# Context scores of the second batch ahead of the context outputs of the first, in an eight-core Mamba and attention kernel

## The edit

On TensorE the score tiles 4 and 5 go ahead of the last value-output product, tile 6 ahead of the first output half of batch 0 and tile 7 ahead of its second; the transposes of batch 1, the mean and the variance of batch 0 are placed anew. ScalarE copies both halves of the value-output products 2 and 3, and VectorE neither. VectorE takes the residual of batch 0 after score tile 7 and the sums of tile 6, and its centring after the sums of tile 7. The waits count the copies anew.

```diff
--- before.py
+++ after.py
@@ -930,6 +930,14 @@
 
             return n // CG, n % CG // QT, n % QT
 
+        def vw_act(r):
+
+            return 7 + r + max(r - 1, 0)
+
+        def vw_dve(r):
+
+            return 3 + min(r, 1)
+
         def gate_bank(b, two):
 
             return bO[two] if b == 0 else (bR, bW)[two]
@@ -1083,8 +1091,8 @@
                     pe.wait_ge(ctx_dve, 2)
                 else:
 
-                    pe.wait_ge(ctx_act, 6 + r)
-                    pe.wait_ge(ctx_dve, 2 + r)
+                    pe.wait_ge(ctx_act, vw_act(r - 1))
+                    pe.wait_ge(ctx_dve, vw_dve(r - 1))
                 for i in range(HALF):
                     for e in range(2):
                         lo, p2 = e * DH, part * HALF + i
@@ -1120,8 +1128,8 @@
             def coutput(b, part):
 
                 pe.wait_ge(ct_evac, b * CG + part * QT + QT)
-                pe.wait_ge(ctx_act, 6 + 2 * b + part + 1)
-                pe.wait_ge(ctx_dve, 2 + 2 * b + part + 1)
+                pe.wait_ge(ctx_act, vw_act(2 * b + part))
+                pe.wait_ge(ctx_dve, vw_dve(2 * b + part))
                 if part == 0:
 
                     if b == 0:
@@ -1145,8 +1153,8 @@
                     pe.wait_ge(xn_ready, ln(2, b) + 1)
                     if b == 0:
 
-                        pe.wait_ge(ctx_act, 10)
-                        pe.wait_ge(ctx_dve, 6)
+                        pe.wait_ge(ctx_act, vw_act(3))
+                        pe.wait_ge(ctx_dve, vw_dve(3))
                 elif b > 0:
 
                     pe.wait_ge(co_evac, B)
@@ -1232,22 +1240,22 @@
             ctransposes(1)
             context_vw(2)
             ctransposes(2)
-            context_vw(3)
-            coutput(0, 0)
-            ctransposes(3)
             cscores(4)
             cscores(5)
+            context_vw(3)
+            ctransposes(3)
+            cscores(6)
+            coutput(0, 0)
+            cscores(7)
             coutput(0, 1)
-            cscores(6)
+            ctransposes(4)
             mean(2, 0)
-            ctransposes(4)
-            cscores(7)
+            ctransposes(5)
             variance(2, 0)
-            ctransposes(5)
             ctransposes(6)
             coutput(1, 0)
+            ctransposes(7)
             pe.wait_ge(ff_in, 16 * len(load[1]))
-            ctransposes(7)
             gate(0, 0)
             coutput(1, 1)
             gate(0, 1)
@@ -1315,6 +1323,9 @@
                 act.wait_ge(ctx_done, 7 + r)
                 nc.scalar.activation(VW[0:DH, r // 2, r % 2 * HALF:(r % 2 + 1) * HALF, :].rearrange("p a d -> p (a d)"),
                                      bO[0][0:DH, :], ACT.Copy).then_inc(ctx_act, 1)
+                if r >= 2:
+                    nc.scalar.activation(VW[DH:P, r // 2, r % 2 * HALF:(r % 2 + 1) * HALF, :].rearrange("p a d -> p (a d)"),
+                                         bO[1][DH:P, :], ACT.Copy).then_inc(ctx_act, 1)
 
             def cexponentials(n):
                 act.wait_ge(csub_done, n + 1)
@@ -1371,17 +1382,18 @@
             cprobs_out(1)
             vw_out(2)
             cprobs_out(2)
+            cexponentials(4)
             vw_out(3)
             cprobs_out(3)
-            cexponentials(4)
             cexponentials(5)
             cexponentials(6)
+            cexponentials(7)
+            cprobs_out(4)
             square(2, 0)
-            cprobs_out(4)
-            cexponentials(7)
+            cprobs_out(5)
             deviation(2, 0)
-            for n in range(5, NC):
-                cprobs_out(n)
+            cprobs_out(6)
+            cprobs_out(7)
             square(2, 1)
             deviation(2, 1)
             nc.scalar.preload_act_table_set("gelu_and_others")
@@ -1516,18 +1528,16 @@
             sums(3)
             vw_out(1)
             scale_shift(1, 1)
-            vw_out(2)
-            vw_out(3)
             subtract_max(4)
             subtract_max(5)
-            residual(0, co_half, 2, V_BO + 1, co_evac)
             sums(4)
             subtract_max(6)
-            centre(2, 0)
             sums(5)
             subtract_max(7)
             sums(6)
+            residual(0, co_half, 2, V_BO + 1, co_evac)
             sums(7)
+            centre(2, 0)
             scale_shift(2, 0)
             residual(1, co_half, 4, V_BO + 1, co_evac)
             centre(2, 1)
```

## The program it belongs to

```python
def _attn(xq, xc, Wq, Wk, Wv, Wo, bo):        # 16 heads of 64
    q = (xq @ Wq).reshape(B, N, HEADS, D_HEAD)
    k = (xc @ Wk).reshape(B, S, HEADS, D_HEAD)
    v = (xc @ Wv).reshape(B, S, HEADS, D_HEAD)
    scores = jnp.einsum('bnhd,bshd->bhns', q, k) * D_HEAD ** (-0.5)
    attn = jax.nn.softmax(scores, axis=-1)
    out = jnp.einsum('bhns,bshd->bnhd', attn, v).reshape(B, N, HEADS * D_HEAD)
    return out @ Wo + bo
...
x = _L0_xattn_ref(x, ctx_768, ...)            # four Mamba layers, keeps 256 rows of width 128
x = _attn(_ln(x, g1, b1), _ln(x, g1, b1), Wq1, Wk1, Wv1, Wo1, bo1) + x
x = _attn(_ln(x, g2, b2), context, Wq2, Wk2, Wv2, Wo2, bo2) + x      # context is [64, 96] per batch
x = _geglu_ff(_ln(x, g3, b3), Wp, bp, Wf, bf) + x
```

## Baseline

| | |
|---|---|
| time, median of 3 runs | 431.62 us |
| the profiled execution's own time | 432.51 us |
| its span on the slowest core (core 4) | 430.7 us |
| spans of the 8 cores | 426.8 to 430.7 us |
| TensorE matmul busy | 374.8 us (87%) |
| VectorE busy | 342.1 us (79%) |
| ScalarE busy | 273.7 us (64%) |
| GpSimd busy | 297.3 us (69%) |
| mean granted TensorE clock, core 4 | 0.972 |

### Its profile

One profiled execution on the slowest core, in us unless ns is written; L12 is line 12 of the kernel. 1 busy time (PEld: TensorE's weight loads), 2 busy tenths in 40 slices (PEclk: granted clock), 3 DMA queues, 4 the chain that ended last, 5 costly groups with the idle time before them and its releaser, 6 DMA issues. The chain is left out here.

```text
span 430.7 us, 5291 instructions; the slowest of 8 cores (426.8 to 430.7 us)
## 1 busy us (share of the span) xinstructions
PE 374.8 (87%) x1646; PEld 248.0 (58%) x1646; DVE 342.1 (79%) x375; ACT 273.7 (64%) x632; POOL 297.3 (69%) x192
## 2 busy tenths in 40 slices
PE   8737998998998998988998976996999989888696
PEld 3424565565565565545665664864666657556375
DVE  1179989999999999989999999944657665575914
ACT  3498499498598598579489586452664557325423
POOL 0289899999999999999999999652434344311300
PEclk9976999999999999999999998999999999999989
DMA  5577197299399694592373491006100000000000
GB/s 152 147 191 207 43 253 214 56 200 312 81 240 288 226 264 99 140 265 88 86 270 87 133 257 54 2 0 200 46 0 2 0 2 2 0 2 0 1 2 24
DMA packets 21923, 49.91 MB, mean 116 GB/s; under 512 B 3044, under 2 KB 11080, under 8 KB 21896
## 3 DMA queue, kind: packets, MB, share of 16 engines
q1 hardware_dynamic: 21896, 49.58, 41.9%
HBM read 48.98 MB, written 0.59 MB: 115 GB/s over the span
## 5 line engine op out<-in xcount | busy, mean ns | idle before, releaser
L295 POOL TENSOR_TENSOR hs<-hs,Cb 128x960 f32<-128x960 f32 (+1 forms) x96 | 181.2, 1929 | 11.9 <-DVE hs L584 9.6
L753 PE MATMUL psY<-hs,eye 128*128 128x320 f32 (+1 forms) x512 | 142.0, 427 | 1.6 <-POOL hs L295 1.6
L584 DVE TENSOR_TENSOR_SCAN hs<-dA,psB 128x960 f32<-128x960 f32 (+1 forms) x72 | 130.3, 1836 | 0.6 <-ACT dA L434 0.6
L753 PEld LDWEIGHTS psY<-hs,eye 128*128 128x128 f32 x512 | 97.9, 193 | 40.9 <-POOL hs L295 4.8
L434 ACT ACTIVATE dA<-dt,A 128x319 f32<-128x319 f32 x184 | 86.3, 546 | 0.0
L564 DVE TENSOR_TENSOR psB<-Bb,psV 128x960 f32<-128x960 f32 (+1 forms) x70 | 67.6, 994 | 0.1
L959 POOL TENSOR_TENSOR pr<-pr,rinv 128x512 f32<-128x512 f32 x32 | 33.4, 1044 | 47.6 <-DVE rinv L1428 47.5
L283 POOL TENSOR_TENSOR dB<-Bb,dtu 128x960 f32<-128x960 f32 x24 | 53.8, 2242 | 0.0
L584 DVE TENSOR_TENSOR_SCAN hs<-psB,dB 128x960 f32<-128x960 f32 x24 | 51.5, 2148 | 2.1 <-issue 1.7
L1294 ACT ACTIVATE pr<-at_S,nmax 128x256 f32<-128x256 f32 x64 | 29.7, 473 | 19.4 <-DVE nmax L1422 19.4
L701 PE MATMUL psP<-xn,big 128*128 128x320 f32 x128 | 36.3, 436 | 6.4 <-issue 4.3
(11 more groups left out here) (188 smaller groups left out, 528.2 us busy)
## 6 DMA issues: line engine op xcount, KB each, us to landing
Bb<-bc_rows SPq DMA_DIRECT2D x38, 480.0 KB, 7.2
Cb<-bc_rows SPq DMA_DIRECT2D x30, 480.0 KB, 12.5
Cb<-bc_rows SPq DMA_DIRECT2D x10, 384.0 KB, 9.2
big<-in_cw SPq DMA_DIRECT2D x4, 512.0 KB, 8.5
Bb<-bc_rows SPq DMA_DIRECT2D x7, 160.0 KB, 8.9
wq<-in_wq SPq DMA_DIRECT2D x2, 512.0 KB, 10.2
wo<-in_wo SPq DMA_DIRECT2D x2, 512.0 KB, 12.3
Cb<-bc_rows SPq DMA_DIRECT2D x6, 160.0 KB, 13.4
```

Source lines behind the costliest of these rows:

```text
L295: nc.gpsimd.tensor_tensor(hs[:, r, 0:n, t0:], hs[:, r, 0:n, t0:], Cb[:, U % 2, n0:n0 + n, t0:], ALU.mult).then_inc(z_done, 1)
L584: nc.vector.tensor_tensor_scan(hs[:, (U * NP + i) % HRING, 0:n].rearrange("p n t -> p (n t)"), decays, drive, 0.0, ALU.mult, ALU.add).then ...
L753: last = nc.tensor.matmul(psY[:, t0:T], eye[:], hs[:, (U * NP + i) % HRING, m, t0:], start=False, stop=(n0 + m == NS - 1))
```

## Timing with the edit

The edit saved 0.7% of the run time.

The changed kernel takes 428.23 us (median; runs from 427.57 to 429.62) against 431.4 us (430.44 to 431.82, five runs now, where 431.62 was the median of three): 3.2 us less, ratio 0.993 with a 95% interval of 0.9905 to 0.9955, that is 1.9 to 4.1 us. The forecast was 427.3 us in a range of 425.8 to 429.8. Executions in which the cores of a die had a lower mean clock and took over 10 us longer are left out of every time here, and the one trace of such an execution (of the kernel before with the short filling) is used only for a stretch in which all its cores had the full clock.

What follows compares the result with a forecast made beforehand. No engine is full; a chain through TensorE's program order, with waits on other engines, bounds the part. 5.9 us idle or slow less 1.4 us new waits gives 4.5, kept as 4.3: 431.6 - 4.3 = 427.3 us, range 425.8 to 429.8.

Steps and rivals of the forecast that it cites:

- The waits that go away: TensorE's idle waits of 0.69, 1.34, 0.52 and 1.97 us around batch 1's softmax, 4.5 us, would be mostly covered.
- The new waits: Batch 0's residual behind four score tiles on VectorE: mean waits 0.6 to 0.7 us, variance 0.7 to 0.8, 1.4 in all.
- The moved copies: ScalarE gets two more value-output copies of about 0.6 us, in time in which it is idle.
- The clock: Granted clock drops to mean 0.76 from 406 us, slowing one transposes' set and one output half: 1.4 us, counted as recovered.
- The sum: From gate-side chain: 5.9 us idle or slow time less 1.4 us new waits, 4.5 us; 4.3 kept for small latencies.
- The way to the other side: Late residual delays batch 0's layer norm: 5.4 us waits plus 1.4 us clock drop replace 5.9, 432.5 us; slower: 0.05.

Runs made afterwards that it cites:

- the short filling: Kernel before plus unused TensorE matmuls, two ahead of the transposes of tile 4 and four ahead of those of tile 6; one run, 432.05 us.
- a filling that was too long: Kernel before plus unused TensorE matmuls, four ahead of the transposes of tile 4 and seven ahead of those of tile 6; ratio 1.0007.

## Review

### Why the prediction was right, and which term was mis-sized

The main cause of the gain is the new order: VectorE gets the four score tiles of the second batch some 4 us earlier and idles only 0.23 us among them, and TensorE's waits behind them shrink from 4.52 to 1.06 us. Measured from the first context score to the end of the last output half, this part took 35.78 us on cores whose clock stayed up, and takes 32.26 us now, on every core. With the new order alone, the copies of the value-output products left on VectorE, it took 32.91 us; with the copies alone moved, 35.80. With score tiles 6 and 7 put back behind the output halves of the first batch and VectorE's list unchanged, VectorE idled 3.21 us, TensorE waited 3.51 us for the residual behind those tiles, and the gain was gone (36.63 to 38.28 us); what two early tiles are worth with a VectorE list that fits them was not run.

- **The waits that go away (predicted 4.5 us): right.** The four waits of TensorE, 0.69, 1.34, 0.52 and 1.97 us, are all gone in the changed kernel. (The prediction calls the 4.5 us waits for probabilities; those are the last three, 3.83 us, and the first is the wait for a copy.)
- **The new waits (predicted 1.4 us): right in place, a little large.** They are 0.53 us before the mean and 0.53 us before the variance, 1.06 in all. 4.52 - 1.06 = 3.46 us, against 3.52 measured. With the residual of the first batch one place earlier on VectorE, the first wait was gone and the part took 31.88 us.
- **The moved copies (predicted: they fit into ScalarE's idle time): right, and worth more than was said.** In the new order they save 0.65 us of this part: left on VectorE, a copy of 0.69 us stood in the middle of the softmax, and TensorE waited 1.17 us for the residual instead of 0.53. In the old order they save nothing.
- **The clock (predicted: 1.4 us come back): the mis-sized term.** In the profile before, a transposes' set of 1.09 instead of 0.63 us and an output half of 2.90 instead of 1.98 us were read on the slowest core and added in full. The fall did come from the idling, and it did go away: with unused matmuls in the waits of the kernel before, all eight cores took 35.78 us. On the core that was read it cost what was said, 37.19 - 35.78 = 1.41 us, and there this part is 37.19 - 32.26 = 4.93 us shorter. But only four of the eight cores had it; the other four have the same waits, the same output half in 1.89 us, and gain only 3.52 us. The step that was too large is from this one core to the kernel's time: the time is that of the slowest core, and in that profile a core without the fall stood at 429.8 us, 0.9 below the slowest at 430.7. Taking the fall away alone could thus bring 0.9 us of the 1.4 in that execution (430.7 = 378.79 + 37.19 + 14.72 and 429.8 = 379.31 + 35.77 + 14.72: start, part, rest).
- **The sum.** Predicted 4.3 us, measured 3.2 with an interval of 1.9 to 4.1. The schedule's own 3.5 us lies in that interval; the 4.3 us that the two profiles show between their slowest cores lies just outside. How much of the fall the slowest core pays on average stays open: a filling that was too long came out at a ratio of 1.0007 (0.9979 to 1.0034), one that fitted left a single run to time. So the term is known to be too large in one profile, and its mean size isn't shown.
- **The way to the other side (late residual, new waits of 5.4 us, the clock still falls): it did not happen.** The new waits are 1.06 us, and in this part the clock falls on no core. It is near, though: with the copies back on VectorE the waits were 1.70 us and the clock fell on three cores (34.58 to 34.60 us), and with tiles 6 and 7 late the wait for the residual was 3.51 us and it fell on all eight. On six of the eight cores the changed kernel's clock does fall later, its lowest mean over a 4 us window from 420 us being 0.75 to 0.85. That is at the end of the program, and no cost shows: what follows the last output half takes 14.7 to 14.8 us with and without it.

### What to carry to other kernels

Where several engines pass tiles on, look for the engine at which the tiles queue (here VectorE, with passes of 0.69 + 0.69 + 0.68 + 0.20 us a tile), and let the feeding engine do first whatever keeps it supplied. Change the two lists together: with two of the four tiles late and VectorE's list left as it was, nothing of the gain remained, since a step that TensorE needs stood behind the late tiles. Where other work can go to a neighbour with idle time, its worth depends on the order: 0.65 us in one, nothing in the other. A gain from a clock that stays up is booked with the share of cores that show the fall, and only as far as the slowest core pays it.

### What was not expected of the hardware

The same program with the same waits lets the granted clock fall on some cores and not on others: with the waits of the kernel before (0.69, 1.34, 0.52, 1.97 us) on 4 of 8 cores (0, 2, 3 and 4), and with the copies alone moved, the first wait then 0.72 us, on 4 of 8 again, but on others (2, 5, 6 and 7). So it isn't a property of the core. With waits of 1.17 and 0.53 us it fell on 3 of 8; with 0.53 and 0.53, or with the waits largely filled, on none; with one of 3.51 us on all 8. Each count is from one execution. Where it fell, the level was the lower one of 1.2 and 2.4 GHz for a few microseconds (mean 0.57 to 0.70 from 408 to 412 us in the profile before), TensorE being busy 2.55 of the 5 us from 406 us on core 4. It cost the stretch 1.4 to 1.7 us, and with the wait of 3.51 us, against the estimate of 35.24 us, 1.4 to 3.0. Core 7 of the kernel before had the same waits, was busy 2.51 of the same 5 us and kept its clock:

```profile
406.00:411.00 5.00, 2.51 (x16) 1.82 (x15) 4.56 (x8) 2.52 (x6) 3.08 (x3) 1.00 0.00 2
```

The Trainium skill, page "TensorE: Matmul & The Clock Gate", section "What's actually happening", says that the array's clock goes to half when the engine has recently been idle, and that the moments at which this is judged run freely and aren't tied to the kernel's start. The half rate after idling agrees with the traces here (mean 0.57 from 408 us on core 4, and none below 1.00 in this part once the waits were filled). The free-running moments could explain why equal waits end differently on different cores; no run here shows them.
